# Graph layer on one core: adj read once, most rows of h summed by 32-row tiles of TensorE instead of 128-row matmuls

### Which function is being tuned?

```python
def _gnn_ref(ego, adj, W_u, diag_u, par_u, W_i, diag_i, par_i, gamma, beta):   # ego: 2048 users, 3072 items
    u = par_u[0] * par_u[1] * (diag_u[:, None] * ego_u @ W_u) + ego_u
    i = par_i[0] * par_i[1] * (diag_i[:, None] * ego_i @ W_i) + ego_i
    e = jnp.concatenate([u, i], axis=0)
    h = adj @ (adj.T @ e)
    out = (h - mean(h)) * rsqrt(var(h) + 1e-5) * gamma + beta + ego
    return out

h = jnp.maximum(_layernorm(x, axis=-1), 0.0)
x = x + _gnn_ref(h, adj, ...)
```

### Which lines change?

Panels are 512 columns wide, ten of them, and every block of `adj` is read once, 104.9 MB in all. Rows 0 to 4095 (eight groups, in two sets of four) are transposed by 32 x 32 blocks in place on VectorE, with no copy between partitions. A turned block then has its 32 columns of `adj` on the 32 partitions where its rows were, so h of these rows is summed by matmuls with 32 rows and 64 columns of the array (`sum_main`): four row tiles, each with its own bank of h, times two column halves (one set each), and the four row tiles of one column half are issued next to each other. For this t is repeated on all four partition quarters in four shifted orders (`repeat_t`). Rows 4096 to 5119 (two groups) are moved by ScalarE and GpSimd, transposed and summed as before (`sum_rest`). t is summed with the row blocks alternating between the column halves and folded when it is turned (`turn_t`). The end is redone too: two matrix products give the centred and the scaled rows, ScalarE squares, VectorE scales, GpSimd adds.

```diff
-    WIDTH = 2 * BANK
-    PANELS = N // WIDTH
+    W = 512
+    PANELS = N // W
     LAST = PANELS - 1
-    BLOCKS = WIDTH // P
-    SEG = WIDTH // NQ
-    SLOT = RB * WIDTH
+    SEG = W // NQ
+    SUB = SEG // Q
+    SET_GROUPS = 4
+    SET = SET_GROUPS * RB
+    SETS = 5
+    REST = (2 * SET_GROUPS, 2 * SET_GROUPS + 1)
+    REST_RB = len(REST) * RB
...
-    KIND = ("read", "move", "move", "move", "move", "read", "move", "turn", "read", "move")
-    MOVES = tuple(g for g in range(GROUPS) if KIND[g] == "move")
-    TURN = KIND.index("turn")
-    READS = tuple(g for g in range(GROUPS) if KIND[g] == "read")
-    KEPT = tuple(g for g in range(GROUPS) if KIND[g] != "read")
-
-    BANKS = ((2, 4), (0, 1), (3, 6), (5, 9), (7, 8))
-    LANDING = 5
-
-    ACT_MOVES = {1: 8, 2: 10, 3: 9, 4: 8, 6: 8, 9: 10}
-    MOVE_BLOCKS = tuple((a, b) for b in range(NQ) for a in range(NQ))
-
-    BATCH = 2
-
-
-    EARLY = {5: 6, 6: 9}
-    LOADS = [(0, g, False) for g in range(GROUPS) if g not in EARLY]
-    for p in range(PANELS):
-        LOADS.append((p, READS[0], True))
-        if p < LAST:
-            LOADS += [(p + 1, 0, False), (p + 1, 1, False), (p + 1, 2, False)]
-        LOADS.append((p, READS[1], True))
-        if p < LAST:
-            LOADS.append((p + 1, 3, False))
-        LOADS.append((p, READS[2], True))
-        if p < LAST:
-            LOADS += [(p + 1, g, False) for g in range(4, GROUPS)]
+
+    BANKS = ((0, 4), (1, 5), (2, 6), (3, 7), (8, 9))
+
+
+    ACT_MOVES = (0, 1)
+    POOL_MOVES = (2, 3)
+    POOL_STEPS = NQ * len(POOL_MOVES)
+
+    SHIFTS = (0, 2, 1, 3)
...
+        sets = sb("sets", [P, SETS, SET * W])
+        rest = sb("rest", [P, REST_RB, W])
+        rest_kept = sb("rest_kept", [P, REST_RB * W])
...
-        def load_second(eng, p, g, quadrants):
-            for q in quadrants:
-                src = adj[g * ROWS:(g + 1) * ROWS, p * WIDTH + q * SEG:p * WIDTH + (q + 1) * SEG]
-                dst = turned_rows(p, g)[q * Q:(q + 1) * Q, :].rearrange("p (m c) -> p m c", c=SEG)
-                eng.dma_start(dst, src.rearrange("(m p) c -> p m c", p=Q)).then_inc(second_in[g], 16)
...
+        def move_blocks(s):
+            dst = rest_kept[:, :].rearrange("p (g a r c) -> p g a r c", g=len(REST), a=NQ, r=RB)
+            src = rest[:, :, :].rearrange("p (g r) c -> p g r c", r=RB)
+            for a in range(NQ):
+                b = shifted(a, s)
+                yield (dst[b * Q:(b + 1) * Q, :, a, :, :], src[a * Q:(a + 1) * Q, :, :, b * SEG:(b + 1) * SEG])
+
+        def shifted(a, s):
+            return (a + s) % NQ
...
             for p in range(PANELS):
-                second(p, READS[0])
-                if p < LAST:
-                    natural(p + 1, 0)
-                    natural(p + 1, 1)
-                    natural(p + 1, 2)
-                second(p, READS[1])
-                if p < LAST:
-                    natural(p + 1, 3)
-                second(p, READS[2])
-                if p < LAST:
-                    for g in range(4, GROUPS):
-                        natural(p + 1, g)
+                for j in range(2):
+                    n = 2 * p + j
+                    if n == set_slot(2, 0):
+                        sp.wait_ge(e_ready, PAIRS)
+                    if n >= SETS:
+
+                        sp.wait_ge(t_turned, (n - SETS) // 2 + 2)
+                    for k in range(SET_GROUPS):
+                        natural(p, j * SET_GROUPS + k)
+                if p:
+                    sp.wait_ge(t_summed, t_count(p - 1, REST[-1]))
+                    sp.wait_ge(moved_act, p)
+                    sp.wait_ge(moved_pool, POOL_STEPS * p)
+                for g in REST:
+                    natural(p, g)
...
+            moved = 0
+            for p in range(PANELS):
+                for g in REST:
+                    pool.wait_ge(landed(p, g), landings(p, g))
+                if p:
+                    pool.wait_ge(rest_summed, p)
+                for s in POOL_MOVES:
+
+                    if p == 0 and s == POOL_MOVES[0]:
+                        pool.wait_ge(res_ready, PAIRS)
+                    else:
+                        pool.wait_ge(moved_pool, moved)
+                    for dst, src in move_blocks(s):
+                        pool.tensor_copy(dst, src).then_inc(moved_pool, 1)
+                    moved += NQ
...
+            def turn(p, g):
+                dve.wait_ge(t_summed, t_count(p, g))
+                tile = nat_rows(p, g).rearrange("p r c -> p (r c)")
+                nc.vector.transpose(tile, tile).then_inc(turned, 1)
+
+            def turn_rest(p):
+                dve.wait_ge(moved_act, p + 1)
+                dve.wait_ge(moved_pool, POOL_STEPS * (p + 1))
+                for half in range(2):
+                    part = rest_kept[:, half * RB * W:(half + 1) * RB * W]
+                    last = nc.vector.transpose(part, part)
+                last.then_inc(rest_turned, 1)
...
+            def repeat_t(p):
+                dve.wait_ge(quads_ready, p + 1)
+                for a, to in ((0, 2), (2, 0)):
+                    last = nc.vector.tensor_copy(t_rep[to * Q:(to + 2) * Q, 2, :], t_rep[a * Q:(a + 2) * Q, 0, :])
+                last.then_inc(reps_ready, 1)
+                for s in SHIFTS[2:]:
+                    for a in range(NQ):
+                        q = shifted(a, s)
+                        last = nc.vector.tensor_copy(t_rep[a * Q:(a + 1) * Q, s, :], t_rep[q * Q:(q + 1) * Q, 0, :])
+                    last.then_inc(reps_ready, 1)
...
+            def sum_rest(p):
+                pe.wait_ge(quads_ready, p + 1)
+                pe.wait_ge(rest_turned, p + 1)
+                for b in range(SUB):
                     for half in range(2):
+                        tile = rest_kept[:, half * RB * W:(half + 1) * RB * W].rearrange("p (m c) -> p m c", c=SEG)
+                        last = nc.tensor.matmul(h_ps[PAIRS - 1][half * D:(half + 1) * D, :],
+                                                t_rep[:, 0, b * D:(b + 1) * D], tile[:, :, b * Q:(b + 1) * Q],
+                                                start=(p == 0 and b == 0), stop=True, skip_group_check=True)
+                        if p == LAST and b == 0 and half == 1:
+
+                            last.then_inc(main_summed, 1)
+                last.then_inc(rest_summed, 1)
+
...
+            def sum_main(p):
+                pe.wait_ge(turned, 2 * SET_GROUPS * (p + 1))
+                for n, s in enumerate(SHIFTS):
+                    if n == 0:
+                        pe.wait_ge(quads_ready, p + 1)
                     else:
+                        pe.wait_ge(reps_ready, (NQ - 1) * p + n)
+                    for b in range(SUB):
+                        for j in range(2):
+                            for a in range(NQ):
+                                q = shifted(a, s)
+                                part = slice(a * Q, (a + 1) * Q)
+                                column = q * SEG + b * Q
+                                nc.tensor.matmul(h_ps[a][j * D:(j + 1) * D, :],
+                                                 t_rep[part, s, b * D:(b + 1) * D],
+                                                 set_rows(p, j)[part, :, column:column + Q],
+                                                 start=(p == 0 and n == 0 and b == 0), stop=True,
+                                                 skip_group_check=True)
 
...
+            sum_t(1, 0)
+            turn_t(0)
+            for g in range(1, GROUPS):
+                sum_t(1, g)
+            for p in range(LAST):
+                sum_rest(p)
+                sum_main(p)
+                turn_t(p + 1)
+                if p + 2 < PANELS:
+                    for g in range(GROUPS):
+                        sum_t(p + 2, g)
+            sum_main(LAST)
+            sum_rest(LAST)
```

More of the change, by code:

```diff
@@ L98, in gnn_layer_kernel @@
         h_ps = [pb(f"h_ps{k}", [P, BANK]) for k in range(PAIRS)]
-        tT_ps = pb("tT_ps", [P, BANK])
-        tr_ps = [pb(f"tr_ps{k}", [P, BANK]) for k in range(2)]
+        tT_ps = [pb(f"tT_ps{k}", [P, BANK]) for k in range(2)]
+        tq_ps = pb("tq_ps", [P, BANK])
         x_in = [sem(f"x_in{u}") for u in range(PAIRS)]
@@ L134, in gnn_layer_kernel @@
         quads_ready = sem("quads_ready")
-        blocks_ready = sem("blocks_ready")
-        h_summed = sem("h_summed")
-        hT_ready = sem("hT_ready")
+        reps_ready = sem("reps_ready")
+        turned = sem("turned")
+        moved_act = sem("moved_act")
+        moved_pool = sem("moved_pool")
+        rest_turned = sem("rest_turned")
+        rest_summed = sem("rest_summed")
+        main_summed = sem("main_summed")
+        hT_act = sem("hT_act")
+        hT_dve = sem("hT_dve")
+        hT_rest = sem("hT_rest")
         h_turned = sem("h_turned")
+        out_squared = sem("out_squared")
+        out_summed = sem("out_summed")
+        out_rooted = sem("out_rooted")
+        out_scaled = sem("out_scaled")
         out_ready = sem("out_ready")
```

(257 more changed lines are left out.)

277 lines of the change are left out of this document (38 added, 239 removed).

### What did one profiled run look like?

The page is one execution under the profiler, slowest core; times in us unless marked ns, Lnnn a source line. Parts: engine busy times, 40 slices in busy tenths (PEclk is TensorE's granted clock), DMA queues, the critical chain, the costliest instruction groups (busy, mean ns, idle before and its releaser), DMA issues.

```text
span 483.4 us, 5124 instructions
## 1 busy us (share of the span) xinstructions
PE 411.6 (85%) x1948; PEld 156.9 (32%) x1948; DVE 391.4 (81%) x378; ACT 338.9 (70%) x426; POOL 28.7 (6%) x30
## 2 busy tenths in 40 slices
PE   0768929456999989999996999998799999697995
PEld 0423304312333324333332333233333333242332
DVE  4665999939899959989993998899299999849912
ACT  3447992394899379799573979938397993848433
POOL 1121700000000000000000000000000000001062
PEclk9989978696999999999998999999799999979999
DMA  7999657374988999999999899999999999969311
GB/s 240 405 408 406 226 195 230 128 316 119 318 298 308 394 306 384 319 316 362 406 351 276 342 269 289 373 406 330 258 353 298 311 405 403 304 134 183 56 59 50
DMA packets 63112, 139.42 MB, mean 288 GB/s; under 512 B 4208, under 2 KB 37488, under 8 KB 63088
## 3 DMA queue, kind: packets, MB, share of 16 engines
q1 hardware_dynamic: 45360, 123.28, 74.0%
q10 hardware_dynamic: 17728, 15.82, 12.5%
HBM read 137.78 MB, written 1.31 MB: 288 GB/s over the span
## 4 chain that ended last, share of the span: by engine, by line
PE 47%; DMA 26%; DVE 10%; ACT 8%; issue 6%; SPq 2%; ACTq 0%; DVEq 0%
PE h_ps L773 29%; DMA landing<-in_adj_dram 26%; PE tT_ps L715 14%; ACT kept L397 6%; DVE kept L569 4%; DVE kept L575 3%; PE tT_ps L723 1%; PE tr_ps L750 1%; PE tr_ps L705 1%; DVE tT_sb L590 1%; SPq L254 1%; SPq L276 1%; SPq L292 0%; PE h_ps L693 0%; ACTq L260 0%
## 5 line engine op out<-in xcount | busy, mean ns | idle before, releaser
L397 ACT ACTIVATE kept<-landing 32x1024 f32<-32x1024 f32 x257 | 271.2, 1055 | 21.9 <-PE h_ps L773 15.9
L715 PE MATMUL tT_ps<-landing,e_sb 128*64 128x512 f32 x768 | 182.9, 627 | 15.6 <-DMA landing<-in_adj_dram 15.6
L569 DVE COPY kept<-landing 32x1024 f32<-32x1024 f32 x207 | 147.0, 710 | 13.4 <-ACT kept L397 7.9
L773 PE MATMUL h_ps<-kept,t_quads 128*64 128x512 f32 x480 | 144.5, 606 | 0.0
L575 DVE STREAM_TRANSPOSE kept<-kept 128x2048 f32<-128x2048 f32 x60 | 134.0, 2280 | 3.2 <-ACT kept L397 2.8
L773 PE MATMUL h_ps<-landing,t_quads 128*64 128x512 f32 x240 | 108.4, 604 | 9.8 <-issue 9.8
L715 PEld LDWEIGHTS tT_ps<-landing,e_sb 128*64 128x64 f32 x768 | 56.3, 144 | 129.6 <-issue 106.9
L575 DVE STREAM_TRANSPOSE landing<-landing 128x2048 f32<-128x2048 f32 x30 | 67.4, 2288 | 4.8 <-DMA landing<-in_adj_dram 4.6
L773 PEld LDWEIGHTS h_ps<-kept,t_quads 128*64 128x64 f32 x480 | 45.2, 140 | 43.6 <-issue 43.1
L773 PEld LDWEIGHTS h_ps<-landing,t_quads 128*64 128x64 f32 x240 | 33.1, 139 | 56.4 <-issue 56.2
L407 ACT ACTIVATE kept<-tr_ps 128x512 f32<-128x512 f32 x40 | 21.9, 595 | 35.7 <-PE tr_ps L705 35.5
(11 more groups left out here) (61 smaller groups left out, 151.0 us busy)
## 6 DMA issues: line engine op xcount, KB each, us to landing
landing<-in_adj_dram SPq DMA_DIRECT2D x48, 2048.0 KB, 13.0
landing<-in_adj_dram SPq DMA_DIRECT2D x30, 512.0 KB, 12.1
landing<-in_adj_dram ACTq DMA_DIRECT2D x30, 512.0 KB, 13.1
kept<-in_adj_dram SPq DMA_DIRECT2D x2, 2048.0 KB, 24.8
x_sb<-in_x_dram SPq DMA_DIRECT2D x5, 256.0 KB, 8.1
out_dram<-x_sb SPq DMA_DIRECT2D x10, 128.0 KB, 1.8
kept<-in_L_gnn_W_u_dram SPq DMA_DIRECT2D x2, 16.0 KB, 4.6
kept<-in_L_gnn_W_i_dram SPq DMA_DIRECT2D x2, 16.0 KB, 3.9
```

The costliest lines, as they stand in the source:

```text
L397: last = nc.scalar.activation(dst, src, ACT.Copy)
L569: last = nc.vector.tensor_copy(dst, src)
L715: last = nc.tensor.matmul(tT_ps[half * D:(half + 1) * D, :], e_sb[:, g * RB + r, :], nat_rows(p, g)[:, r, half * BANK:(half + 1) * BANK], ...
L773: last = nc.tensor.matmul(h_ps[k][half * D:(half + 1) * D, :], t[:, b, :], tile, start=(p == 0 and b == 0), stop=True, skip_group_check=True)
```

### How fast was the old version?

| | |
|---|---|
| time, median of 3 (lowest to highest) | 482.26 us (481.45 to 484.45) |
| span of the profiled execution | 483.4 us |
| TensorE matmuls, busy | 411.6 us (85%) |
| VectorE busy | 391.4 us (81%) |
| ScalarE busy | 338.9 us (70%) |
| GpSimd busy | 28.7 us (6%) |
| read from HBM | 137.78 MB, 288 GB/s over the span |
| chain that ended last | PE 47%, DMA 26%, DVE 10%, ACT 8%, issue 6% |

### What was predicted before the run?

TensorE was taken to bound the middle. Start near 70 us, ten times 4.6, eight times 20 and end 21 make 297 us; ten main sums of 27.3 give 570, stated as 560, 8 times in 10 between 435 and 650.

### Faster or slower?

The kernel now needs 8.3% less time.

The changed kernel takes 443.44 us (441.04 to 444.68, 4 runs), the kernel before 482.47 us beside it: a ratio of 0.917, 95% interval 0.912 to 0.922. It is faster by 39 us, where 560 us and slower had been forecast. The profiled execution spans 439.3 us. Medians and ranges in this document are of all executions of a kernel, while ratios and their intervals leave out single executions in a slower state.

What follows compares the result with a forecast made beforehand.

Steps and rivals of the forecast that it cites:

- 560 us and slower: Whole kernel: 560 us expected; slower by over 1% given 0.60, within 1% 0.03, faster by over 1% 0.37.
- the number of small matmuls at work at once: Main sum, 256 passes a panel: four tiles at once likeliest, 27.3 us; eight would take 13.7 us, two 55 us.
- the forecast's own sum: Whole kernel: 297 us plus ten main sums of 27.3 us gives 570 us; 560 was stated, more overlap being likelier.
- The reasons given: Main sum: four tiles sharing a column half are issued first, and each second pass waits for its first, hence four.
- the price of a step: TensorE: two 64-column matmuls, one in each column half, start together; a pair of passes takes 0.43 us.
- The first sum of h: Start of the kernel: the first main sum starts near 70 us, as both first panels' t must be summed.
- summing t: Each round: eight times 20 us, just above 18.3 because half of a panel's loads wait for the main sum.
- the two remaining groups and the turning of t: Each of ten panels: 4.6 us for these two parts together.
- strongest other way: Main sum: all eight tiles at once, 13.7 us, kernel near 435 us; faster by over 1% was given 0.37.

### Why was the prediction wrong, and why the kernel is faster?

**The step that failed is the number of small matmuls at work at once.** The prediction took the 128 matmuls of 32 rows and 64 columns that sum h of a panel at 27.3 us, four tiles at once. Measured: 13.92 us a panel, 256 passes in 32 steps of 0.43 us, eight at once. Over ten panels that is 134 us too much, and the forecast's own sum, 570 us, less 134 is 436, beside a profiled span of 439.3 us. With both sets forced into one column half from the second panel on, the same kernel took 564.5 us at 27.63 us a panel, so the size given to four tiles was right, and the choice of four was not.

The reasons given were that the four row tiles of one column half are issued before the other half, and that each matmul's second pass must wait for its first. They don't lead to four. If the issue stopped at the first pass that must wait, only the next tile's first pass would share a step with it: two at once, 129 steps or 55 us a panel. If it doesn't stop there, nothing in this order holds the other column half back. Four was a middle between the two that no mechanism in the text supports.

**Why eight.** TensorE doesn't stop at the first pass that must wait. With the four matmuls of one tile issued in a row, 256 passes took 58.6 us in 132 steps, where starts strictly in order need 225 steps, 96 us or more. An estimate from the start times of both kernels is that each tile can hold three passes waiting behind the one at work before the issue stops: stepped through the two issue lists, this gives 132 and 32 steps, as the traces have. In the changed kernel a tile never has more than one pass waiting before the other tiles' passes come, so all eight are at work from the first step. Nor is the order of the tiles special: with the two column halves of a row tile next to each other the kernel took 442.65 us, the same.

The trace of the kernel before had already held this. Its pair of matmuls in the two column halves starts with both first passes, at 219.52 us, and both second passes follow at 219.94 and 219.95; had the issue stopped at the first matmul's second pass, the other matmul would have begun a step later. The prediction used those rows for the price of a step and passed over what they say of waiting. The Trainium skill, "TensorE: Matmul & The Clock Gate", section "The mechanism", shows row tiles overlapping, and says that weight loads are pulled ahead but that matmuls start strictly in order. The overlap agrees with these runs (eight tiles: 110 us of passes, 256 times 0.43, in 13.92 us, 7.9 times); the strict order doesn't, by the 13.92 and the 58.6 us above, and the measurement decides.

**What was right.** The first sum of h begins at 69.5 us (forecast near 70); summing t takes 20.9 us a round (20); the two remaining groups and the turning of t 4.5 us (4.6). That the main sum decides the sign, with 435 us for eight at once, was in the prediction as its strongest other way.

**Where the 39 us come from.** The main cause is that eight small tiles at once make h of 4096 rows as cheap on TensorE as 128-row matmuls (139.9 us for eight groups, 36.1 us for two groups by 128-row matmuls), so that these rows need neither a second read nor a copy between partitions. With four at once the same kernel is slower than the old one, 564.5 us. Of what falls away, the second read is what had held the middle: with it cut to an eighth in the old kernel, that took 462.0 us instead of 482.8, and its middle shrank from 338.5 to 314.0 us; the changed kernel's middle is 317.6 us. The copies had been free there (485.9 us with nearly all of them left out after the first panel), and three quarters of TensorE's transposes are worth about 5 us.

The other piece is the start: the first sum of h began at 94.8 us and now begins at 69.5. In the old trace the stretch before it is VectorE's:

```profile
60.00:94.80 34.80, 18.03 (x88) 9.10 (x86) 34.29 (x33) 18.61 (x23) 0.00 (x0) 0.75 0.53 181
```

VectorE is busy 34.3 of 34.8 us with copies and transposes of the first panel, TensorE 18.0 us, and the DMA share is 0.53. The new kernel copies between partitions only for a fifth of the rows, on ScalarE and GpSimd, and its first panel is half as wide, so there is half as much to transpose before h can begin; its DMA share up to that point is 0.97. This is read from the two traces. No run leaves out the first panel's copies or narrows the old panel, so how the 25 us divide between the two stays open. The end is 2 us longer.

### What carries over to other kernels?

Where a layout leaves the contraction (the dimension that is summed over) on 32 partitions, count the passes of the small matmuls, divide by the number of different tiles that take turns in the issue order, and multiply by the time of one full pass. Here eight tiles of 32 x 64 cost no more than full matmuls, four tiles twice as much, and four matmuls of one tile in a row four times as much.

Before blaming a busy engine, look at the DMA share of the stage. The old kernel's middle, at a share of 0.97, became 24.5 us shorter when fewer bytes were read, and not at all when ScalarE had 189 us less of copies to do. The old start, at 0.53, was another case: there VectorE had no time left.

### What did the runs show of the hardware?

- In steps of 0.43 us, passes of float32 matmuls in eight different 32 x 64 tiles run at once (13.92 us for 256 passes, 32 steps of eight starts). In four tiles 256 passes take 27.63 us, and with eight passes in a row on each tile 58.55 us.
- TensorE starts passes of other tiles past waiting ones: with eight passes in a row on each tile, two start in 124 of 132 steps, where strict order would need 225 steps. Three passes waiting in each tile is an estimate that gives these 132 steps and the 32 of the changed kernel.
- In the kernel with one tile's matmuls in a row, the granted clock was 1.00 in the main sum at 157.8 us and 0.50, the lower of the two levels (1.2 GHz), in the one at 497 us, which took 111.55 us instead of 58.55. TensorE had done the same work before both: main sums of about two small tiles at a time, with sums of t between. Six of the first eight main sums ran at the full pace, and why the clock fell in the others stays open. In the changed kernel, with eight at a time, no slice of the page was under 0.9.
